# The loop over the experts written with labels: each tile count's program closes the loop itself

## The diff under test

On TensorE, VectorE and ScalarE the `Fori` over the experts is written out with labels: a register, a top label, and one end label. Each `whole(nt)` ends with its own addition to the register and its own compare and branch to the top; when the loop is over it branches to the end label. The nest of If and Else becomes the same comparisons in the same order, with the program of ten tiles behind the last comparison and the others after it in falling order of tiles. `chunk`, the inner loops, the semaphores and the load of the row count are the same. No branch carries a prefetch hint, in either kernel.

```diff
             def experts(eng, chunk):
-                with eng.Fori(0, E) as e:
+
+                mine = [eng.engine]
+                name = f"experts_{len(loops)}"
+                loops.append(name)
+                top, end = f"{name}_top", f"{name}_end"
+                index = nc.alloc_registers(f"{name}_i", engines=mine)
+                nc.regs_mov(index, 0)
+                nc.br(top, engines=mine)
+                with nc.body(top, valid_engines=mine):
+                    e = nc.snap(index, min_val=0, max_val=E - 1)
                     n_e = eng.value_load(counts[0:1, bass.ds(e, 1)], min_val=0, max_val=T)
 
                     def whole(nt):
@@
                         chunk(nt, e, NCH - 1, (NCH - 1) % 2, NCH // 2, False, True)
-
-                    by_tiles(eng, n_e, whole)
+                        nc.regs_alu(index, index, 1, op=ALU.add)
+                        left = f"{name}_{nt}_left"
+                        eng.br_lt(index, E, on_true=top, on_false=left)
+                        with nc.body(left, valid_engines=mine):
+                            nc.br(end, engines=mine)
+
+                    def pick(sizes):
+
+                        if len(sizes) == 1:
+                            whole(sizes[0])
+                            return
+                        more = f"{name}_over_{sizes[0]}"
+                        eng.br_lt(n_e, sizes[0] * P + 1, on_true=f"{name}_{sizes[0]}", on_false=more)
+                        with nc.body(more, valid_engines=mine):
+                            pick(sizes[1:])
+
+                    pick(TILES)
+                    for nt in reversed(TILES[:-1]):
+                        with nc.body(f"{name}_{nt}", valid_engines=mine):
+                            whole(nt)
+                nc.switch_bb(end)
+
+            loops = []
```

## What the kernel has to compute

```python
def _L0_ffn_ref(x, ln_gamma, ln_beta, router_w, w12, w3):   # E = 8, K = 2, D = 512, D_FF = 2048
    ...
    logits = jnp.clip(xf @ router_w.T, -CLAMP, CLAMP)
    top_v, top_i = jax.lax.top_k(logits, K)
    ...
    C = max(1, math.ceil(T * K * CAP_FACTOR / E))           # 1280 slots for each expert
    kept = pos < C
    slot = jnp.where(kept, experts * C + pos, E * C)
    buf = jnp.zeros((E * C + 1, D), x.dtype).at[slot].set(xf[tokens])
    xb = buf[:E * C].reshape(E, C, D)
    gu = jnp.einsum('ecd,efd->ecf', xb, w12)
    g, u = jnp.split(gu, 2, axis=-1)
    h = jax.nn.silu(g) * u
    yb = jnp.einsum('ecf,edf->ecd', h, w3).reshape(E * C, D)
    ys = yb[jnp.minimum(slot, E * C - 1)] * (weights * kept.astype(weights.dtype))[:, None]
    out = jnp.zeros((T, D), x.dtype).at[tokens].add(ys)
    return out.reshape(Bq, Sq, D)
```

## Baseline

| | before |
|---|---|
| time, median of 3 runs | 2902.11 us |
| profiled execution | 2903.15 us |
| span of the profile | 2901.4 us |
| TensorE matmuls busy | 2691.8 us (93%) |
| TensorE weight loads busy | 2418.3 us (83%) |
| VectorE busy | 1399.5 us (48%) |
| ScalarE busy | 982.7 us (34%) |
| GpSimd busy | 412.7 us (14%) |
| DMA, mean | 72 GB/s |
| chain that ended last | PE 72%, issue 4%, DVE 1%, ACT 1% |

### One profiled run, no edit

The page is one execution under the profiler, slowest core; times in us unless marked ns, Lnnn a source line. Parts: engine busy times, 40 slices in busy tenths (PEclk is TensorE's granted clock), DMA queues, the critical chain, the costliest instruction groups (busy, mean ns, idle before and its releaser), DMA issues.

```text
span 2901.4 us, 41353 instructions
## 1 busy us (share of the span) xinstructions
PE 2691.8 (93%) x14486; PEld 2418.3 (83%) x14487; DVE 1399.5 (48%) x2725; ACT 982.7 (34%) x2543; POOL 412.7 (14%) x393
## 2 busy tenths in 40 slices
PE   6999999759998999989999799989999899979977
PEld 5888888659997888868888688878888799979967
DVE  5777777534443434434443344434444344435545
ACT  4766766322223222222222322222223222233333
POOL 3455454310001000020000200010001100030020
PEclk8999999869999999999999899999999999989989
DMA  7522221222113111041111321131112311132232
GB/s 249 199 73 93 83 80 64 73 113 81 43 43 77 60 44 43 22 82 59 44 43 43 61 81 65 44 84 46 43 43 62 77 44 43 44 68 111 74 111 76
DMA packets 60135, 209.49 MB, mean 72 GB/s; under 512 B 9564, under 2 KB 9836, under 8 KB 51602
## 3 DMA queue, kind: packets, MB, share of 16 engines
q1 hardware_dynamic: 43282, 175.30, 16.8%
q0 software_dynamic: 16640, 31.69, 5.8%
HBM read 145.60 MB, written 67.70 MB: 74 GB/s over the span
## 4 chain that ended last, share of the span: by engine, by line
PE 72%; issue 4%; DVE 1%; ACT 1%; DMA 0%; DVEq 0%; POOL 0%; ACTq 0%; POOLq 0%
PE bank L1364 72%; PE bank L1370 1%; DVE yacc L1303 1%; DVE slotsT_lo L1271 0%; ACT slotsT_hi L1185 0%; DMA raw<-in_moe_w_dram 0%; DVE h L1323 0%; DVE w_lo L1258 0%; ACT w_hi L1181 0%; POOL out_dram L1161 0%; DVE w_lo L1265 0%; ACT h_hi L1226 0%; ACT yout L1212 0%; DVEq L1302 0%; DVEq L1269 0%
## 5 line engine op out<-in xcount | busy, mean ns | idle before, releaser
L1364 PE MATMUL bank<-slotsT_hi,w_hi 128*128 128x384 f32 (+2 forms) x2560 | 892.5, 349 | 104.4 <-issue 101.2
L1364 PE MATMUL bank<-slotsT_lo,w_hi 128*128 128x384 f32 (+2 forms) x2560 | 888.9, 347 | 0.0
L1364 PE MATMUL bank<-slotsT_hi,w_lo 128*128 128x384 f32 (+2 forms) x2560 | 886.7, 346 | 0.0
L1364 PEld LDWEIGHTS bank<-slotsT_hi,w_hi 128*128 128x128 f32 x2560 | 486.1, 190 | 137.1 <-issue 104.8
L1323 DVE TENSOR_TENSOR h<-silu,bank 128x384 f32<-128x384 f32 (+2 forms) x320 | 183.7, 574 | 844.3 <-PE bank L1364 843.2
L1364 PEld LDWEIGHTS bank<-slotsT_lo,w_hi 128*128 128x128 f32 x2560 | 486.5, 190 | 25.1
L1364 PEld LDWEIGHTS bank<-slotsT_hi,w_lo 128*128 128x128 f32 x2560 | 485.9, 190 | 22.3
L1226 ACT CAST h_hi<-h 128x384 fp32r<-128x384 f32 (+2 forms) x320 | 169.3, 529 | 749.3 <-DVE h L1323 749.3
L1220 ACT ACTIVATE silu<-bank 128x384 f32<-128x384 f32 (+2 forms) x320 | 162.0, 506 | 755.5 <-PE bank L1364 755.1
L1364 PE MATMUL bank<-w_hi,h_hi 128*128 128x512 f32 x1008 | 401.2, 398 | 7.1 <-DVE yacc L1303 7.1
L1303 DVE TENSOR_TENSOR yacc<-bank,yacc 128x512 f32<-128x512 f32 x464 | 317.8, 688 | 183.7 <-PE bank L1364 176.0
(11 more groups left out here) (158 smaller groups left out, 2922.0 us busy)
## 6 DMA issues: line engine op xcount, KB each, us to landing
raw<-in_moe_w_dram SPq DMA_DIRECT2D x65, 1536.0 KB, 6.2
xrow<-expert_rows SPq DMA_DIRECT2D x42, 520.0 KB, 9.2
expert_rows<-zeros SPq DMA_DIRECT2D x40, 520.0 KB, 7.8
xin<-in_x_dram SPq DMA_DIRECT2D x16, 512.0 KB, 3.7
xres<-in_x_dram SPq DMA_DIRECT2D x16, 512.0 KB, 3.7
out_dram<-xres SPq DMA_DIRECT2D x16, 512.0 KB, 3.5
probs<-in_L_xattn_Wq_dram SPq DMA_DIRECT2D x1, 1024.0 KB, 10.6
probs<-in_L_xattn_Wo_dram SPq DMA_DIRECT2D x1, 1024.0 KB, 6.8
```

The source lines that it names most:

```text
L1364: last = nc.tensor.matmul(out_ap, st, mv, start=(at == 0), stop=(at == n - 1))
```

## Measured

Change in run time: -1.3%.

The changed kernel takes 2862.51 us, the median of four runs (2860.38 to 2863.34), against 2902.24 us in four runs of the kernel before. The ratio is 0.9865 with an interval of 0.9851 to 0.9880: 39.7 us less. The profiled execution has a span of 2861.4 us.

What follows compares the result with a forecast made beforehand. The prediction took TensorE to bound the expert stage. Seven boundaries, each 3.5 us shorter, save 24.5 us from the earlier kernel's 2902.24 us, giving a forecast of 2878 us, range 2864 to 2891 us.

Steps and rivals of the forecast that it cites:

- far jumps whose code must be fetched: TensorE's seven waits between experts, 12.46 us at the least, read as a chain of jumps to far code.
- all three engines lose the same jump: At expert boundaries, VectorE and ScalarE lose the same jump as TensorE; no separate size given.
- A longer chain of exits for large programs: Leaving the If/Else nest: no longer exit seen; 13.52 us wait follows a short program, 12.46 us a ten-tile one.
- one of the two jumps put at 3.5 to 4 us: At each expert boundary, exit and back edge together cost 7 to 8 us, one of them 3.5 to 4 us.
- the entry into the first expert: TensorE's wait before the first expert, 5.37 us, subtracted from a boundary's wait to price exit plus back edge.
- The prediction's sum: Seven expert boundaries at 3.5 us each, 24.5 us saved; the exit from the last expert brings nothing.
- The clock: First twelve matmuls after a wait take 4.66 us against 2.76 us later; shorter waits still end slow, nothing counted.
- The way to the other side: Inner back edges, two in each of eight experts, stop being hidden: 32 us lost, about 2909 us; slower chance 0.04.

## Afterwards

### Why the direction was right and the size too small

**What the boundaries are.** The prediction read seven waits of 12 to 16 us between experts as far jumps whose code must be fetched, one after another. That was right, and it is the main cause: at every boundary before the change TensorE jumped to a shared loop close (add one, compare, branch) that stood behind all eight programs, and from there to the top. The change lets each program close the loop itself, so the stop at the far close is gone. TensorE's waits for nothing but its instructions fell from 101.2 to 62.0 us, 39.2 us of the 39.7 us that the kernel gained. With the labels kept and only the shared close put back behind the programs the kernel took 2902.35 us, the time of before. With the shared close right ahead of the loop's top, so that the jump to it stays, it took 2867.74 us.

**The fetches.** At the ten-to-ten boundary TensorE's instruction queue brought four 16 KB blocks before the first matmul, and two after the change. The Trainium skill's page "Runtime: NRT & Kernel Launch", section "Instruction fetch mechanics", says: "Branching breaks sequential prefetch." By it a branch target that isn't held must be fetched before the engine goes on. The traces agree.

**Which engine.** The prediction said that all three engines lose the same jump. They do, but nearly all of the gain comes from TensorE's. With the change on TensorE alone the kernel took 2864.06 us, against 2862.51 us with all three, a difference inside their intervals.

**A longer chain of exits for large programs.** The prediction saw no sign that a large program leaves the nest of If and Else in more steps than a small one, and the runs bear this out: the kernel whose programs each end with a single jump to a shared close behind them executed 41353 instructions, exactly as many as the kernel before, and took the same time.

**The step that failed: one of the two jumps put at 3.5 to 4 us.** The prediction took the exit (the jump to the close) and the back edge (the jump from there to the top) together as a boundary's 12.5 to 13.5 us less the 5.4 us of the entry into the first expert, 7 to 8 us. It halved that and took the lower end. The halving was wrong: over the first six boundaries the exit, taken out alone, was worth 5.0 us on average (30.1 us in all). The other way round, one more far stop on the path added 4.5 to 6.0 us at five boundaries (5.1 us on average) and 26.9 us to the whole. At the ten-to-nine boundary the wait was 13.39 us before and 7.94 us after, so the exit cost 5.45 us; by the prediction's own subtraction (7.94 us less the first entry's 5.61) 2.3 us are left for the back edge.

The sum of 7 to 8 us was somewhat small as well, since the first entry isn't a clean price for a later one. From five to three tiles after the change no block was fetched for the top, and the whole entry took 4.28 us. Against that the back edge at the ten-to-nine boundary comes to 3.7 us, still less than the exit. Why the exit costs more is shown only in part: before the change a block beside the one with the top was fetched at nearly the same time (2255.6 and 2255.7 us), and after it was not. That this second block holds up the one with the top was argued from these times, not tried.

**What the prediction left out: the seventh boundary.** From the five-tile to the three-tile expert the wait fell by 9.24 us, from 13.52 to 4.28 us, some 4 us more than one stop. The prediction's sum priced all seven boundaries alike. After the change no block at all was fetched for the jump to the top: the only one before the first matmul, at 2734.0 us, is read as that of the next program. TensorE had fetched seven other blocks since the one with the top, at 2549.5 us, and still held it. Before, the far close was one block more, and the top was fetched again, at 2765.8 or 2766.1 us. Queue 8 brought five blocks before the first matmul there before the change and one after, where each other boundary lost two. The stop taken out thus saved a second one behind it.

The prediction's sum was seven times 3.5, 24.5 us. Seven exits at the measured 5.0 us are 35.1 us, and the seventh boundary's second fetch adds 4.2 us, together 39.3 us.

**The clock.** The prediction counted nothing for TensorE's slow start after a wait, and that held: over the six boundaries ahead of the last one the first twelve matmuls took 28.1 us together before the change and 28.5 us after. At the ten-to-ten boundary they took 4.97 us before, at a granted clock of 0.58, and 5.48 us after, at 0.51, mostly the lower of the two levels (1.2 of 2.4 GHz); twelve matmuls soon after took 2.76 us, at 1.00.

**The way to the other side.** The prediction's way to a slower kernel was that the inner loops' back edges would no longer be hidden once the code moved. None came out: TensorE's issue waits are eight in number before and after. In a ten-tile expert (961 to 1273 us, before) TensorE fetched six blocks in 312 us, though the inner loop runs three times over code of several blocks, so the inner back edges find most or all of their code held.

### What to carry to other kernels

When a program is larger than what the engine holds, count the stops at code it doesn't hold on the way round an outer loop, and look where the code stands, not only how many branches there are. A shared loop close behind large alternative programs is such a stop of its own; let each program close the loop, or put the close beside the loop's top, which here gave 34 of the 40 us. Look for it in waits of the bounding engine that no semaphore ends and beside which the instruction queues are busy, and price a stop by a boundary with one more or one less, not by dividing a wait into equal parts.

### What the runs showed of the hardware

- A far stop cost TensorE 4.1 to 6.6 us where one was taken out (six boundaries) and 4.5 to 6.0 us where one was put in (five boundaries). The 16 KB block itself takes about 1.0 us in the DMA records, and up to 2.6 us in the kernel before where two come together; what fills the rest of a stop the traces don't show.
- TensorE goes on holding code that it has run, read from which fetches are missing (the records don't name what a block holds). The block with the loop's top was still there when it was one of the last eight fetched (after the change, from the five-tile expert on), and was fetched again when it was the ninth back (after the change, the ten-tile expert that starts at 937 us: 930.0, 933.4, 938.2, 959.3, 984.3, 1007.7, 1034.8, 1228.2, 1250.2, and the top again at 1278.7 us). The Trainium skill's page "Runtime: NRT & Kernel Launch", section "Instruction fetch mechanics", gives TensorE 128 KiB in blocks of 16 KiB, and the trace agrees with those eight. The same section speaks of a window of two pages for branches; for TensorE the measurement differs, since a jump back over seven later blocks found its target held.
- Entries differ by how many blocks they fetch. After the change the boundary into the seven-tile program fetched three blocks before its first matmul at 1640.6 us (1629.3, 1634.2, 1638.1 us) and waited 11.46 us; the boundary from ten tiles into ten fetched two and waited 7.70 us. That the place of a program against the bounds of the blocks decides this was not tried.
